# Query parts stored three times, the recurrence by blocks of 512, and the retention gate moved to GpSimd

### Which function is being tuned?

```python
# softmax attention (first layer, and twice in conv+MoE sublayers)
scores = einsum('bhqd,bhkd->bhqk', q, k) / sqrt(D)          # causal, softmax, @ v, @ W_out
# retention
scores = einsum('bhtd,bhsd->bhts', q, k) * decay_mask
denom  = clip(abs(scores).sum(-1), 1.0, 50000.0)
ret    = einsum('bhts,bhsv->bthv', scores / denom, v)
ret    = ret * rsqrt(mean(ret * ret, -1) + EPS)
y      = ((x @ W_g + b_g) * ret) @ W_o + b_o
# RWKV: xx is x shifted by one position, w = -exp(time_decay), u = time_first
k, v, r = (x*mix + xx*(1-mix)) @ W{k,v,r}
for kk, vv in steps:
    p  = max(pp, u + kk); e1 = exp(pp - p); e2 = exp(u + kk - p)
    y  = (e1*aa + e2*vv) / (e1*bb + e2)
    p2 = max(pp + w, kk); e1 = exp(pp + w - p2); e2 = exp(kk - p2)
    aa, bb, pp = e1*aa + e2*vv, e1*bb + e2, p2
out = (sigmoid(r) * y) @ Wo
```

### What does the change do?

It has three parts. The q parts are stored three times in DRAM, so one transfer brings the three copies of a part for all four heads: 6 transfers load a block's rows in place of 15, SP and ACT issue them in place of POOL, and three blocks instead of two are loaded ahead of the attention. In the retention, the product of gate and output is taken head by head on POOL within the heads stage (the bias add also moves there), and the rest of the norm becomes the head of the output stage, scaled and consumed by blocks. The RWKV stage is rewritten by blocks of 512: the mix goes into the weights (two matmuls that add up in PSUM), POOL has no part, the division becomes exp(-ln x) on ACT and one Newton step on DVE, the receptance uses Sigmoid, and the output projection stands in the same stage.

```diff
-def load_q(eng, tile, q_dram, g, which, cols, sig):
-    rows = q_dram.rearrange("(h d) a t -> h a d t", d=D)
-    for h, a in which:
-        at = slice(a * PARTS * D, (a + 1) * PARTS * D)
-        eng.dma_start(tile[at, h, cols], bcast(rows[g * HG + h, a][:, cols], 1, PARTS)).then_inc(sig.sem, 16)
-EARLY = 2
+def load_q(eng, tile, q_dram, g, parts, cols, sig):
+    rows = q_dram.rearrange("a (g h d) c t -> a g (d c) h t", h=HG, d=D)
+    for a in parts:
+        eng.dma_start(tile[a * PARTS * D:(a + 1) * PARTS * D, :, cols], rows[a, g][:, :, cols]).then_inc(sig.sem, 16)
+NROWS = 2 * PARTS
+EARLY = 3
...
@@ qkv_stage
+        def load_rows(eng, c):
+            eng.wait_ge(stored[c].sem, stored[c].at(NS))
+            cols = slice(c * BANK, (c + 1) * BANK)
+            load_k(eng, rows[1], parts_dram[1], 0, range(PARTS), cols, begun[c])
+            load_q(eng, rows[0], parts_dram[0], 0, range(PARTS), cols, begun[c])
...
+                if rows:
+                    load_rows(act, EARLY - 1)
...
-                    for s in range(2):
-                        sp.dma_start(parts_dram[s][:, :, cols], turned_sb[:, c % 2, s]).then_inc(stored[c].sem, 16)
+                    for copy in range(PARTS if rows else 1):
+                        sp.dma_start(parts_dram[0][:, :, copy, cols].rearrange("a p t -> p a t"), turned_sb[:, c % 2, 0]).then_inc(stored[c].sem, 16)
+                    sp.dma_start(parts_dram[1][:, :, cols], turned_sb[:, c % 2, 1]).then_inc(stored[c].sem, 16)
+                    if rows and 0 < c < EARLY:
+                        load_rows(sp, c - 1)
...
@@ retention_heads_stage, POOL
+                def gate_head(h):
+                    pool.wait_ge(o_used.sem, o_used.at(2 * h + 1))
+                    g, r = (t[:, :, bass.ds(h * VD, VD)] for t in (gate, ret))
+                    nc.gpsimd.tensor_tensor(g, g, r, ALU.mult).then_inc(gated.sem, 1)
...
+                nc.gpsimd.tensor_tensor(x[:], x[:], bcast(w["b_o"][:], 1, NT), ALU.add).then_inc(biased.sem, 1)
                 with pool.Fori(1, H // 2) as n:
                     for par in range(2):
+                        gate_head(2 * n + par - 2)
                         body(2 * n + par, par)
+                gate_head(H - 2)
+                gate_head(H - 1)
...
@@ HeadNorm.dve, run at the head of the output stage
+        for q in range(NQ):
+            tiles = slice(QC * q, QC * q + QC)
+            gv = self.gate[:, tiles, :].rearrange("p t (h v) -> p t h v", v=VD)
+            nc.vector.tensor_tensor(gv, gv, bcast(ms[:, tiles], 3, VD), ALU.mult).then_inc(self.scaled.sem, 1)
...
@@ rwkv_stage, DVE; each of these works on 512 positions
+                def exponents(q):
+                    before, here = cols(q), after(q)
+                    dve.wait_ge(k_fed.sem, k_fed.at(q + 1))
+                    chain(nc.vector.tensor_tensor_scan(pmax[:, here], bcast(wneg[:, 0], 1, BANK), kp[:, q, :], ..., ALU.add, ALU.max))
+                    nc.vector.scalar_tensor_tensor(gap[:, before], kp[:, q, :], w["first"][:, 0:1], pmax[:, before], ALU.add, ALU.subtract).then_inc(gap_ready.sem, 1)
+                    nc.vector.tensor_tensor(add[:, before], kp[:, q, :], pmax[:, here], ALU.subtract).then_inc(k_used.sem, 1)
+                    nc.vector.scalar_tensor_tensor(grow[:, before], pmax[:, before], wneg[:, 0:1], pmax[:, here], ALU.add, ALU.subtract).then_inc(args.sem, 1)
+                def sums(q):
+                    # two scans (den, num), then low = e1*den + e2 and top = e1*num + e2*v: 8 operations
...
+                def divide(q):
+                    dve.wait_ge(seeded.sem, seeded.at(q + 1))
+                    chain(nc.vector.tensor_tensor(low[:, before], low[:, before], seed[:, before], ALU.mult))
+                    chain(nc.vector.scalar_tensor_tensor(seed[:, before], low[:, before], 2.0, seed[:, before], ALU.subtract, ALU.mult))
+                    dve.wait_ge(sig_ready.sem, sig_ready.at(q + 1))
+                    chain(nc.vector.scalar_tensor_tensor(top[:, before], top[:, before], -1.0, seed[:, before], ALU.mult, ALU.mult))
+                    nc.vector.tensor_tensor(y_t[:, before], top[:, before], sig[:, before], ALU.mult).then_inc(y_ready.sem, 1)
...
+                for q in range(NQ):
+                    exponents(q)
+                for q in range(NQ):
+                    sums(q)
+                    if q > 0:
+                        divide(q - 1)
+                    if q > 1:
+                        add_out(q - 2)
+                divide(NQ - 1)
+                add_out(NQ - 2)
+                add_out(NQ - 1)
...
-                chain(nc.vector.reciprocal(grow[:], grow[:]))
...
@@ rwkv_stage, ACT
+                for q in range(NQ):
+                    act.wait_ge(low_ready.sem, low_ready.at(q + 1))
+                    chain(nc.scalar.activation(ln_low[:, cols(q)], low[:, cols(q)], ACT.Ln))
+                    nc.scalar.activation(seed[:, cols(q)], ln_low[:, cols(q)], ACT.Exp, scale=-1.0).then_inc(seeded.sem, 1)
```

More of the change, by code:

```diff
@@ L351, in transpose_stage, with output_stage @@
         kept.done(len(units))
-def output_stage(k, w, pairs, x, turns=()):
+def output_stage(k, w, pairs, x, turns=(), norm=None):
     nc = k.nc
@@ L374, in turn @@
                         pe.wait_ge(kept.sem, kept.at(n - 3))
+                    if norm and n % NP == 0:
+                        pe.wait_ge(norm.scaled.sem, norm.scaled.at(n // NP + 1))
                     for i in range(QC):
@@ L399, in _ @@
             def _(act):
+                if norm:
+                    norm.act(act)
                 for n, (_, dst) in enumerate(units):
@@ L405, in _ @@
             def _(dve):
+                if norm:
+                    norm.dve(dve)
                 for i in range(NT):
@@ L413, in output_stage @@
         used.done(NT)
+        if norm:
+            norm.done()
 def project_stage(k, jobs, add_to=False):
@@ L475, in qkv_stage @@
         stored = parts_stored(k)
+        NS = 16 * ((PARTS if rows else 1) + 1)
         begun, padded = [k.counter(f"block{c}_rows_loaded") for c in range(EARLY)], k.counter("rows_padded0")
@@ L645, in _ @@
                         pool.dma_start(dst, src).then_inc(loaded.sem, 16)
[L646 to L651, removed]
             @block.sync
@@ L824, in _ @@
                 wait_parts(act, stored)
[L825 removed]
+                load_q(act, uq[0], parts_dram[0], 0, range(PARTS), OTHER_COLS, loaded[0])
                 act.wait_ge(v_cleared.sem, v_cleared.at(1))
@@ L1399, in linear_divide_stage, with retention_heads_stage @@
         step.done(counts[0])
-def retention_heads_stage(k, w, v, parts_dram, part, diag, ret):
+def retention_heads_stage(k, w, v, parts_dram, part, diag, ret, gate, x):
     nc = k.nc
@@ L1445, in retention_heads_stage @@
         NL = 2 * PARTS * 16
-        q_rows, k_rows = (parts_dram[s].rearrange("(h d) a t -> h a d t", d=D) for s in range(2))
+        q_rows = parts_dram[0][:, :, 0, :].rearrange("a (h d) t -> h a d t", d=D)
+        k_rows = parts_dram[1].rearrange("(h d) a t -> h a d t", d=D)
         order = []
@@ L1648, in retention_heads_stage @@
         o_used.done(2 * H)
[L1651 to L1693, removed]
-                counts.append(chain.n)
-        step.done(counts[0])
-        for s in (squared, ms_ready, std_ready, gated, biased):
-            s.done(1)
@@ L1704, in rwkv_stage, with __init__, act, dve @@
-def rwkv_stage(k, w, xn_t, out_t):
+        biased.done(1)
+        gated.done(H)
+class HeadNorm:
+    def __init__(self, k, w, part, diag, ret, gate, ctx):
+        self.k, self.part, self.diag, self.ret, self.gate = k, part, diag, ret, gate
+        self.den = k.sb("ret_den", [P, NT, H], F32, ctx)
+        self.sq = k.sb("ret_sq", [P, NT, H * VD], F32, ctx)
+        self.ms = k.sb("ret_ms", [P, NT, H], F32, ctx)
+        self.step, self.squared, self.ms_ready, self.std_ready, self.scaled = (
+            k.counter("ret_" + n) for n in ("step", "squared", "ms", "std", "scaled"))
+    def act(self, act):
+        nc, ms = self.k.nc, self.ms
+        nc.scalar.activation(self.sq[:], self.ret[:], ACT.Square).then_inc(self.squared.sem, 1)
+        act.wait_ge(self.ms_ready.sem, self.ms_ready.at(1))
+        nc.scalar.sqrt(ms[:], ms[:]).then_inc(self.std_ready.sem, 1)
+    def dve(self, dve):
+        nc, den, ms, sq = self.k.nc, self.den, self.ms, self.sq
+        chain = Chain(dve, self.step)
+        by_head = den[:].rearrange("p t h -> p h t")
+        chain(nc.vector.tensor_reduce(by_head, self.part[:], AX.X, ALU.add))
+        chain(nc.vector.tensor_tensor(by_head, by_head, self.diag[:], ALU.add))
+        chain(nc.vector.tensor_scalar(den[:], den[:], 1.0, 50000.0, ALU.max, ALU.min))
+        chain(nc.vector.reciprocal(den[:], den[:]))
+        dve.wait_ge(self.squared.sem, self.squared.at(1))
+        chain(nc.vector.tensor_reduce(ms[:], sq[:].rearrange("p t (h v) -> p t h v", v=VD), AX.X, ALU.add))
```

(119 more changed lines are left out.)

119 lines of the change are left out of this document (35 added, 84 removed).

### What does the profiler show before the change?

One profiled execution on the slowest core, in us unless ns is written; L12 is line 12 of the kernel. 1 busy time (PEld: TensorE's weight loads), 2 busy tenths in 40 slices (PEclk: granted clock), 3 DMA queues, 4 the chain that ended last, 5 costly groups with the idle time before them and its releaser, 6 DMA issues. The chain is left out here.

```text
span 2684.5 us, 39917 instructions
## 1 busy us (share of the span) xinstructions
PE 2156.7 (80%) x13300; PEld 941.8 (35%) x13300; DVE 1866.5 (70%) x4587; ACT 1366.5 (51%) x1941; POOL 440.1 (16%) x702
## 2 busy tenths in 40 slices
PE   3589999945799536558999998997037999999898
PEld 2122332224444334422233323664022223322565
DVE  6688788656577776668878874335968888884433
ACT  3246666762699443334566676224133566667221
POOL 5200110010344304030002002000221001101000
PEclk8799999977899768779999999998568999999899
DMA  6401010001011000050011000000033010100000
GB/s 167 114 1 37 2 37 1 1 1 47 36 49 48 9 0 1 0 149 25 1 37 37 1 1 1 1 0 0 0 98 75 1 37 10 29 1 2 1 1 16
DMA packets 36769, 72.26 MB, mean 27 GB/s; under 512 B 8556, under 2 KB 23916, under 8 KB 35924
## 3 DMA queue, kind: packets, MB, share of 16 engines
q1 hardware_dynamic: 29652, 59.55, 8.3%
q0 software_dynamic: 6416, 9.94, 1.3%
q10 hardware_dynamic: 540, 0.75, 0.1%
HBM read 56.18 MB, written 13.63 MB: 26 GB/s over the span
## 5 line engine op out<-in xcount | busy, mean ns | idle before, releaser
L846 ACT ACTIVATE probs<-score 128x1024 f32<-128x1024 f32 x960 | 825.5, 896 | 521.3 <-PE score L912 518.1
L970 DVE TENSOR_REDUCE max_part<-stat 128x1 f32<-128x512 f32 x1152 | 721.7, 683 | 110.0 <-PE stat L860 108.3
L925 PE MATMUL pv<-probs,v_ones 128*9 128x512 f32 (+3 forms) x3840 | 443.0, 533 | 0.7 <-ACT out_turned L837 0.5
L967 DVE CUSTOM_DVE_ANT_0 masked_scores<-stat,mask_row 128x128 f32<-128x128 f32 (+3 forms) x768 | 343.0, 487 | 104.8 <-PE stat L860 103.3
L860 PE MATMUL stat<-first_group_k,first_group_q 128*128 128x512 bf16 (+2 forms) x960 | 301.5, 368 | 89.4 <-PEq L491 38.5
L820 POOL TENSOR_SCALAR_AFFINE_SELECT probs<-probs 128x256 f32<-128x256 f32 x384 | 154.0, 406 | 1239.1 <-ACT probs L846 1235.6
L860 PE MATMUL stat<-group_k,group_q 128*128 128x512 bf16 (+2 forms) x960 | 288.7, 350 | 15.1 <-DVE max_part L970 9.1
L912 PE MATMUL score<-first_group_q,first_group_k 128*128 128x512 bf16 x960 | 263.1, 358 | 9.2 <-DMA first_group_q<-row_max_turned 8.1
L912 PE MATMUL score<-group_q,group_k 128*128 128x512 bf16 x960 | 254.1, 350 | 5.1 <-DMA group_q<-row_max_turned 2.8
L1918 ACT ACTIVATE gate<-gate_ps 128x512 f32<-128x512 f32 x128 | 76.4, 597 | 263.9 <-PE gate_ps L1893 263.1
L860 PEld LDWEIGHTS stat<-first_group_k,first_group_q 128*128 128x128 bf16 x960 | 93.9, 99 | 272.1 <-DVE max_part L970 123.2
(11 more groups left out here) (295 smaller groups left out, 2385.8 us busy)
## 6 DMA issues: line engine op xcount, KB each, us to landing
group_k<-k_parts SPq DMA_DIRECT2D x18, 384.0 KB
group_q<-q_parts SPq DMA_DIRECT2D x72, 96.0 KB
q_parts<-parts_t SPq DMA_DIRECT2D x16, 384.0 KB, 2.9
k_parts<-parts_t SPq DMA_DIRECT2D x16, 384.0 KB, 3.6
head_q<-q_parts SPq DMA_DIRECT2D x48, 96.0 KB
head_k<-k_parts SPq DMA_DIRECT2D x48, 96.0 KB
first_group_k<-k_parts SPq DMA_DIRECT2D x9, 384.0 KB
first_group_q<-q_parts SPq DMA_DIRECT2D x36, 96.0 KB
```

Of the source, the lines that this page charges most:

```text
L846: nc.scalar.activation(probs[:, n % PSLOTS, :, 0:width], sc[hp][:, :, 0:width], ACT.Exp, scale=scale).then_inc(expd.sem, 1)
L925: last = nc.tensor.matmul(acc[32 * h:32 * h + D + 1, f:BANK], v9[:, kt, g * HG + h, :], probs[:, (2 * t + h // 2) % PSLOTS, h % 2, 0:BANK ...
L967: nc.vector.tensor_tensor_reduce(masked[:, at % 2, 0:width], ring[n % RBANKS][:, 0:width], w["mask_row"][:, BANK - width:BANK], 1.0, NEG, ...
L970: nc.vector.reduce_max(into, ring[n % RBANKS][:], AX.X).then_inc(stat_used.sem, 1)
```

### How long did it take before?

| what | us |
|---|---|
| time before, median of 3 (lowest, highest) | 2687.38 (2686.81, 2688.54) |
| profiled execution, its own time | 2686.29 |
| its span | 2684.5 |
| PE busy | 2156.7 (80%) |
| DVE busy | 1866.5 (70%) |
| ACT busy | 1366.5 (51%) |
| POOL busy | 440.1 (16%) |
| retention heads stage, 690 to 902: DVE busy, ACT busy | 153.45, 181.92 |
| retention norm and output stages, 902 to 945: DVE busy, PE busy | 33.13, 12.25 |
| RWKV and its projection, 1860 to 1943: DVE busy, PE busy | 74.19, 18.13 |
| mean granted clock of TensorE, whole span | 0.907 |

### What was predicted before the run?

All engines meet at each stage's end, and DVE sets the end in the retention's norm stage and the recurrence. The terms 15 - 3 + 25 + 1 sum to 38 us gained, so 2649 us; range 2635 to 2666.

### Did it help?

Run time went down by 1.5%.

The changed kernel takes 2645.82 us (median of 4 executions, 2640.89 to 2651.22) against 2687.19 us before (2686.81 to 2688.54). The ratio is 0.9846, with a 95% interval of 0.9824 to 0.9867: 41.4 us less, 36 to 47 us by the interval. The executions of the changed kernel lie up to 10 us apart; so do those of the kernel before in a later session (2683.88 to 2695.20 over 19 executions).

A forecast was written before the change was run, and what follows sets the result against it.

The forecast's parts named there:

- 15 us gained in the retention's norm stage: Retention norm stage: 12 us from two DVE operations no longer held up by POOL, 3 us from output starting after a quarter.
- 3 us lost in the retention's heads stage: Retention heads stage: 16 small products and one 4.7 us bias add on POOL may block DVE, put at 3 us.
- 25 us gained in the recurrence: Recurrence stage: 58 us in place of 83, with the 12.95 us reciprocal and the blocking by POOL gone.
- 1 us at the attentions' starts: Three attention starts: 0 to 1 us gained at each, 1 us in all; fewer issues, but stores double in bytes.
- ln and exp did fit beside VectorE's work: Recurrence: ACT's ln and exp fit beside DVE's 52 us of block work; no size of their own.
- 4 us until the first keys: Recurrence start: 4 us until the first keys, added to 52 us of DVE blocks and 2 us of tail.
- a block's sums: Recurrence, DVE work in each of four blocks: the sums take 6.4 us.
- its division: Recurrence, DVE work in each of four blocks: the divide takes 2.6 us.
- hold up two VectorE operations: Retention norm stage: POOL's product and bias add stretch DVE operations to 8.28 and 4.36 us; each falls to about 0.4 us.
- TensorE could start after a quarter of the scaling: Retention norm stage: the 4.42 us scaling now starts the output after a quarter, 3 us more gained.
- may block DVE's own two-input operations there: Retention heads stage: POOL's 16 small products and 4.7 us bias add may block DVE's two-input operations, put at 3 us.
- the tripled stores hold the last rows back: Attention starts, part of the strongest opposing case: with POOL stalls and table loads, must cost 45 us, near 2694 us; slower 0.03.

### Why was the prediction right, and where a size was off?

The prediction was 2649 us, 38 us less, with a range of 2635 to 2666; measured were 2645.82 us, 41.4 us less. Its four terms were 15 us gained in the retention's norm stage, 3 us lost in the retention's heads stage, 25 us gained in the recurrence and 1 us at the attentions' starts. The first and third came out within 1 us; the loss in the heads stage was put too high, and the starts gave about the sum that was forecast, but by one large gain and two losses.

**Main cause: less time on VectorE in the recurrence, 25.1 us.** The forecast was 25 us, and the stage went from 82.6 to 57.5 us. With the new recurrence alone in the kernel before, the same stretch (with its layer norm) took 68.2 in place of 93.4 us and the kernel 2659.05 us, 28.5 us less. From the first scan to the last block's addition, 52 us, VectorE never waits, so its own operations set the stage's length. Two of the causes have a price of their own. First, GpSimd: with its four operations put on VectorE in the old stage, the passes of 6.0 to 6.5 us fell to 2.3 us, and the stretch took 86.2 in place of 93.4 us although VectorE had four passes more. Second, the reciprocal: put back into the new stage on 512 columns, it costs 3.35 us each, and the stretch takes 76.0 us in place of 68.3; the eight table loads that left ScalarE with ln and exp gave nothing back, so ln and exp did fit beside VectorE's work, as the prediction had it. The rest is not shown by a run of its own, only by the two traces: the mix moved into the weights brings the first scan from 11.8 to 2.7 us after the stage's start, and the output projection inside the stage leaves 3.2 us after the last product where 7.2 us stood. These four figures (7.2, 7.7, 9.1 and 4.0 us) are not shares of one sum: they come to 28.0 us and the stage to 25.1 us, and no run shows how the 2.9 us between them divide.

That the forecast of this stage came out to a tenth is in part luck, as its terms were off in ways that cancel: 4 us until the first keys were 2.7 us, while a block's sums were put at 6.4 us and took 6.5 to 6.6 us, and its division was put at 2.6 us and took 2.8 us, since a short pass costs 0.69 us, often with 0.03 us of gap, not 0.65 us.

The Trainium skill, SBUF — State Buffer, section "SBUF: two separate sides", has VectorE and GpSimd share one pair of ports under an exclusive lock: a GpSimd operation and a VectorE operation that runs in a two-port mode, or that has two SBUF inputs while GpSimd's reads SBUF, exclude each other, and the one that starts first holds the pair to its end. On the waiting the trace of the kernel before agrees: GpSimd's pass of 4.49 us began 0.32 us ahead of VectorE's, which leaves 4.17 us to wait and then 2.29 us of VectorE's own, 6.46 us, where 6.32 us was measured. On who goes first the records agree only in part: at the first pair of the same stage VectorE's pass began 0.04 us ahead and was the one held up, 6.00 us beside GpSimd's 3.81 us.

**The norm stage, 14.0 us; the forecast was 15 us.** The prediction said that a product and a bias add on GpSimd hold up two VectorE operations, and that TensorE could start after a quarter of the scaling. Both held: the addition held up by GpSimd's product fell from 8.28 to 0.60 us and the clamp held up by its bias add from 4.36 to 0.29 us, together 11.8 us where 12 were forecast, and TensorE starts 3.7 us sooner after the scaling's start. It then takes 1.4 us longer to the stage's end, so this half gave 2.3 us where 3 were forecast. With the retention part alone the stage took 27.2 in place of 41.8 us.

**The price in the heads stage: forecast 3 us, measured under 1 us.** This is the term that was mis-sized. Over four kernels with the product and the bias add in the heads stage the stage took 212.5 to 213.4 us, over four without 212.1 to 212.7 us: 0.7 us more on the mean. The prediction said that 16 small products and the bias add on GpSimd "may block DVE's own two-input operations there". They didn't. Timeline of the kernel after, second head:

```profile
717.60 4.52 POOL L1517 TENSOR_TENSOR X<-X,b_o 128x2048 f32<-128x2048 f32 x1
...
720.54 0.41 DVE L1624 TENSOR_TENSOR ret_out<-own_out_ps,ret_out 128x256 f32<-128x256 f32 x1
...
721.42 2.48 DVE L1633 TENSOR_TENSOR own_scores<-abs_dve_ps,keep_kq 128x512 f32<-128x512 f32 x4
722.08 0.73 POOL L1505 TENSOR_TENSOR ret_gate<-ret_gate,ret_out  x1
```

Both of VectorE's operations have one input in PSUM. The first runs within GpSimd's 4.52 us and takes the 0.41 us that it took before; the second has GpSimd's product inside it and takes 2.48 us for four, as before. All 64 lie between 681 and 693 ns (678 to 692 before). What was held up elsewhere has its inputs in SBUF alone (the addition of 8.28 us, the passes of 6.0 to 6.5 us, and the clamp of 4.36 us with its one input), and every VectorE operation of this loop that reads anything reads PSUM.

**The attentions' starts: forecast 1 us, measured about 1 us, but not as forecast.** The prediction took 0 to 1 us gained at each of three starts. Four kernels have the new transfers (the changed one, the transfers alone, and the changed one with the reciprocal put back or with the loads of the last rows moved back in order), four the old. The stretch from the layer norm to the first attention's start is 66.3, 66.8, 67.7 and 66.9 us with the new, against 70.5, 71.5, 70.5 and 70.7 us with the old; to the second 67.6 to 68.0 against 66.3 to 66.7 us; to the third 67.4 to 69.5 against 66.3 to 67.5 us. So on the mean the first gains 3.9 us, and the others lose 1.2 and 1.5 us, 1.2 us gained in all. Issues on SP's queue ahead of the second attention, kernel after:

```profile
1157.38 3.07 SPq L97 DMA_DIRECT2D first_group_k<-k_parts  x3
1160.50 1.26 SPq L104 DMA_DIRECT2D first_group_q<-q_parts  x3
1161.80 1.95 SPq L671 DMA_DIRECT2D q_parts<-parts_t  x3
```

The last block's parts are ready at 1159.4 (the cut on VectorE starts at 1158.12 and takes 1.23 us), but SP is busy with the second block's rows until 1161.8: the stores leave 2.4 us late. In the kernel before they left at once, and the stage's end came 3.2 us after GpSimd's last issue. At the first attention those 3.2 us were 6.8 us; why, no run here shows. The prediction named as a danger that the tripled stores hold the last rows back. ScalarE does wait for the last block's stores at the first attention's start: with those loads moved behind its first work, its first exponential came 2.4 us sooner, but the attention took 482.1 us against 481.4, so no price of that wait is shown. Alone, the new transfers take 2.0 us off the kernel (ratio 0.9989, 0.9978 to 1.0000).

Together the stages' terms give 25.1 + 14.0 - 0.4 + 4.2 - 1.2 - 0.3 = 41.4 us from the two traces, and all other stretches net 1.3 us more. Against the forecast of 38 us, 2.6 us of the 3.4 us come from the heads stage and 1.7 us from the starts, less 1.0 us in the norm stage; the 1.7 us are within the scatter of the starts from kernel to kernel.

### What carries over to other kernels?

Handing elementwise work with SBUF operands to GpSimd while VectorE runs passes with both inputs in SBUF can be worse than doing it on VectorE: here GpSimd's four passes held VectorE up for 16 us, and VectorE did them itself in 9. The gate product and bias add on GpSimd beside operations that read PSUM cost some 0.7 us in a stage of 213 us, hardly more than its scatter, so the place to put it is under a loop whose VectorE operations read PSUM. And before one prices a change of ScalarE's work, ask whether it is waited for: eight table loads were free, while each VectorE operation counted in full.

### What did the runs show of the hardware?

**Which of the two goes first can change, and that moves the old kernel's time.** In the trace with the retention part alone, the stretch with the old recurrence took 89.9 us in place of 93.4. Its timeline:

```profile
1892.93 2.29 DVE L1774 TENSOR_TENSOR carry_factor<-mixed,wkv_den 128x2048 f32<-128x2048 f32 x1
1892.97 6.60 POOL L1791 TENSOR_TENSOR mixed<-mixed,wkv_num 128x2048 f32<-128x2048 f32 x1 [20.27 <-DVE wkv_num L1770]
1895.26 6.47 DVE L1775 TENSOR_TENSOR carry_factor<-carry_factor,mixed 128x2048 f32<-128x2048 f32 x1
```

Both engines were released by the same scan. Here VectorE began 0.04 us ahead and took 2.29 us, while GpSimd's pass took 6.60 us; in the kernel before GpSimd began 0.32 us ahead, took 4.49 us, and VectorE's took 6.32 us. To go second costs VectorE 4 us here. The start in the record does not tell who goes first when the two lie this close: at the stage's first pair VectorE's record began 0.04 us ahead in both traces, and it was VectorE that was held up, 6.00 us beside GpSimd's 3.81 us. What decides is open.

**Not every VectorE operation on SBUF is held up.** Beside GpSimd's product of 8.83 us in the old norm stage, a reduction with one SBUF input took 0.95 us, as it does with GpSimd quiet. Beside the last 4.3 us of GpSimd's last pass in the old recurrence, the reciprocal took its usual 12.95 us. The clamp, also with one SBUF input, was held up: 4.36 us in place of 0.29. The reduction in the kernel before, and the reciprocal in the trace with the retention part alone:

```profile
902.48 0.95 DVE L1678 TENSOR_REDUCE ret_den<-abs_part 128x256 f32<-128x768 f32 x1 [0.33 <-PEq L1455]
```

```profile
1906.15 6.43 POOL L1794 TENSOR_TENSOR mixed<-mixed,kvr 128x2048 f32<-128x2048 f32 x1
1908.26 12.95 DVE L1779 RECIPROCAL carry_factor<-carry_factor 128x2048 f32<-128x2048 f32 x1
```

**A switch of ScalarE's table.** From the end of the ln at 1881.90 to the start of the exp at 1883.21 pass 1.31 us, of which the load is 1.28 us. The load for the way back, at 1883.86, takes 1.28 us too.

**Granted clock without a cause in the code.** The stretch from the third layer norm to the heads stage took 82.3 us at a granted clock of 0.83 in one trace and 87.7 us at 0.74 in another, with the same code there; TensorE was busy 53.7 and 59.4 us with the same 192 matmuls. A difference of 5 us in one such stretch of one trace is therefore no evidence. The two stages that carry this result scatter less: the stretch with the new recurrence took 68.2 to 68.3 us in three traces, that with the old 93.4, 93.6 and 89.9 us, and the norm and output stage 26.7 to 27.7 us in four traces against 41.7 to 42.1 us in four.
